# Local attention: the cosine product reads the projection's PSUM bank instead of its SBUF copy

### What is the reference?

```python
def attn_layer(x, Wqkv, qs, ksc, Wo):
    qkv = x @ Wqkv
    q, k, v = jnp.split(qkv, 3, -1)
    ...
    q = l2norm(q) * qs
    k = l2norm(k) * ksc
    freqs, scale = rotary_tables(n)
    cos, sin = (jnp.cos(freqs), jnp.sin(freqs))
    q = q * cos * scale + rotate_half(q) * sin * scale
    inv = 1.0 / scale
    k = k * cos * inv + rotate_half(k) * sin * inv
    out = local_attention(q, k, v)
    ...
    return out @ Wo
```

### Which lines change?

The cosine product takes its input from the PSUM bank that the projection wrote. It starts once the squares of its chunk are done, where it started once the copy was. TensorE writes a chunk's bank again once the cosine product of the chunk two before is done, where it did so once its squares were. ScalarE's copy no longer waits for the cosine product of the tile before, but still for the sine product, which goes on reading the copy.

```diff
                         if i >= 2:
-                            pe.wait_ge(sq_ready, 4 * k + i - 1)
+                            pe.wait_ge(scaled_cos, 4 * k + i - 1)
                         elif k:
                             pe.wait_ge(values_ready, 2 * (k - 1) + i + 1)
...
                         act.wait_ge(projected, 6 * k + i + 1)
                         if k:
-                            act.wait_ge(scaled_cos, 4 * (k - 1) + i + 1)
                             act.wait_ge(scaled_sin, 4 * (k - 1) + i + 1)
...
-                        dve.wait_ge(raw_ready, 4 * k + i + 1)
+                        dve.wait_ge(sq_ready, 4 * k + i + 1)
                         if k >= 2 and i % 2 == 0:
                             dve.wait_ge((k_turned, q_turned)[i // 2], 2 * (k - 1))
                         dve.tensor_tensor(rp[:, par, i, :].rearrange("p (h d) -> p h d", h=8),
-                                          raw[:, i, :].rearrange("p (h d) -> p h d", h=8),
+                                          proj[:, i % 2, :].rearrange("p (h d) -> p h d", h=8),
                                           tab[:, k * LD:(k + 1) * LD][:, None, :].to_broadcast([P, 8, LD]),
                                           ALU.mult).then_inc(scaled_cos, 1)
-                        dve.wait_ge(sq_ready, 4 * k + i + 1)
```

### Where does the old version spend its time?

How to read it: one execution, slowest core, us unless ns; L and a number is a source line. 1 busy time by engine, 2 the same in 40 slices (tenths; PEclk the granted TensorE clock), 3 DMA queues, 4 the chain that set the end, 5 groups by cost and what they waited for, 6 DMA issues and landing times. The chain is left out here.

```text
span 6618.3 us, 178451 instructions
## 1 busy us (share of the span) xinstructions
PE 5572.6 (84%) x75307; PEld 3144.6 (48%) x75696; DVE 4524.2 (68%) x6166; ACT 3526.8 (53%) x6654; POOL 2587.9 (39%) x1798
## 2 busy tenths in 40 slices
PE   8758998759879898988888885889889888888898
PEld 6324444223326465555555552333455555555554
DVE  4337654367748585968686765765878787868696
ACT  1223555216656565656565651556566666656565
POOL 3010000010017474747474651000666565757474
PEclk9879999869999899999999996999899999999999
DMA  0011110020103222323222222110332222223232
GB/s 12 10 46 26 26 26 7 4 49 16 16 33 79 67 73 68 76 69 76 69 72 73 69 76 59 20 17 1 89 84 62 83 65 80 70 76 76 69 76 75
DMA packets 207872, 353.84 MB, mean 53 GB/s; under 512 B 46740, under 2 KB 90644, under 8 KB 202932
## 3 DMA queue, kind: packets, MB, share of 16 engines
q1 hardware_dynamic: 205984, 338.66, 20.1%
q10 hardware_dynamic: 1080, 3.54, 0.3%
HBM read 110.68 MB, written 10.56 MB: 18 GB/s over the span
## 5 line engine op out<-in xcount | busy, mean ns | idle before, releaser
L1455 POOL TENSOR_TENSOR la_tm<-la_raw,l_tables 128x512 f32<-128x512 f32 x768 | 1146.2, 1493 | 951.8 <-ACT la_raw L1243 886.0
L939 ACT ACTIVATE ca_p<-ca_s 128x512 f32<-128x512 f32 (+3 forms) x1920 | 912.0, 533 | 931.0 <-PE ca_s L843 606.3
L962 DVE TENSOR_REDUCE ca_mx<-ca_a 128x1 f32<-128x1024 f32 (+7 forms) x1152 | 1013.1, 909 | 491.0 <-PE ca_a L843 300.3
L1121 PE MATMUL la_proj<-l_qkv,la_xs 128*128 128x512 f32 x2304 | 1194.0, 618 | 151.7 <-DMA la_xs<-l_xa 90.0
L1443 POOL TENSOR_TENSOR la_rp<-la_rp,la_tm 128x512 f32<-128x512 f32 x720 | 1032.4, 1444 | 16.2 <-DVE la_rp L1360 16.2
L1360 DVE TENSOR_TENSOR la_rp<-la_raw,l_tables 128x512 f32<-128x512 f32 x768 | 805.5, 1049 | 157.8 <-ACT la_raw L1243 157.5
L1013 POOL TENSOR_TENSOR l_tables<-l_tables,l_qk_scale 128x1024 f32<-128x1024 f32 x56 | 139.3, 2518 | 1668.7 <-ACTq L59 1181.2
L867 PE MATMUL ca_a<-ca_k,ca_q 128*128 128x512 bf16 (+3 forms) x1835 | 555.9, 368 | 224.6 <-DMA ca_q<-c_zero 85.5
L899 PE MATMUL ca_s<-ca_q,ca_k 128*128 128x512 bf16 (+3 forms) x1808 | 547.0, 351 | 53.6 <-DMA ca_q<-ca_mt 33.9
L1243 ACT ACTIVATE la_raw<-la_proj 128x512 f32<-128x512 f32 x768 | 477.8, 622 | 206.0 <-PE la_proj L1121 201.9
L1346 DVE TENSOR_TENSOR la_rp<-la_rp,la_rn 128x512 f32<-128x512 f32 x768 | 572.6, 805 | 9.1 <-ACT la_rn L1308 9.1
(11 more groups left out here) (233 smaller groups left out, 8704.3 us busy)
## 6 DMA issues: line engine op xcount, KB each, us to landing
la_vw<-l_vn SPq DMA_DIRECT2D x1152, 132.0 KB
la_vw<-l_vn SPq DMA_DIRECT2D x768, 66.0 KB
l_tables<-c_tables SPq DMA_DIRECT2D x14, 2048.0 KB, 11.3
l_qkv<-l_qkv SPq DMA_DIRECT2D x14, 1536.0 KB, 6.2
ca_q<-s_q SPq DMA_DIRECT2D x108, 128.0 KB
la_xs<-l_xa SPq DMA_DIRECT2D x384, 32.0 KB, 2.3
ca_k<-s_k SPq DMA_DIRECT2D x81, 128.0 KB
l_wo<-l_wo SPq DMA_DIRECT2D x14, 512.0 KB, 7.0
```

The costliest lines, as they stand in the source:

```text
L939: act.activation(pt[:, s % 3, h, off:GW], s_ps[:, k % 3, off:GW], ACT.Exp).then_inc(b_exp, 1)
L962: dve.tensor_reduce(mx[:, h, i, s:s + 1], a_ps[:, u % 2, 0:width], AX.X, ALU.max).then_inc(event_done, 1)
L1121: pe.matmul(proj[:, i % 2, :], xs[:, par, :], lw.qkv[:, i * GW:(i + 1) * GW], start=True, stop=True).then_inc(projected, 1)
L1455: m = pool.tensor_tensor(t, r, w.to_broadcast([P, 8, 2, LD // 2]), ALU.mult)
```

### How fast was the old version?

| what | value |
|---|---|
| median of three runs | 6599.19 us |
| lowest and highest | 6577.56 and 6606.92 us |
| the profiled execution, its time | 6620.22 us |
| the profiled execution, its span | 6618.3 us |
| granted TensorE clock, mean | 0.925 of full speed |
| busy: TensorE, VectorE, ScalarE, GpSimd | 84%, 68%, 53%, 39% |
| cosine product (line 1360), 768 times | 805.5 us busy, 1049 ns mean |
| sum of squares (line 1367), 768 times | 517.7 us busy, 674 ns mean |
| sine product on GpSimd (line 1455), 768 times | 1146.2 us busy, 1493 ns mean |
| add on GpSimd (line 1443), 720 times | 1032.4 us busy, 1444 ns mean |
| chunk copy on ScalarE (line 1243), 768 times | 477.8 us busy, 622 ns mean |

### What happened to the run time?

Run time went up by 1.1%.

The changed kernel takes 6663.89 us in the median of six runs (6645.95 to 6677.06), the kernel before 6600.78 us in the runs beside it. The ratio is 1.0106, with a 95% interval of 1.0081 to 1.013: slower by 63 us by the medians and by 70 us by the ratio. The profiled execution took 6677.06 us, with a span of 6675.2 us and a mean granted TensorE clock of 0.928, where it was 0.925. The clock does not explain the difference.

A forecast was written before the change was run, and what follows sets the result against it. The prediction took TensorE's fixed order of work to bound a step more often than VectorE. From 6599 us it added 100 us for the new wait and took back 20 us: about 6680 us, range 6570 to 6750 us.

The forecast's parts named there:

- gain of 20 us: Steps in which VectorE was late gain from two shorter cosine products between division and maximum; 20 us taken back.
- The product becomes 0.68 us, whatever GpSimd does, and VectorE is 280 us less busy: VectorE's cosine product, reading PSUM: about 0.68 us every time, from a mean of 1049 ns; 280 us less VectorE busy time.
- The relief is off the path: Most of VectorE's saved time, and of GpSimd's, falls where VectorE waits for TensorE anyway, so it shortens little.
- The strongest way to the other side: VectorE's lateness at the maximum sets most steps: 0.37 us saved twice in 192 steps, about 6457 us; faster by over 0.5%: 0.19.
- The gain lies between the division and the maximum: In steps with VectorE late, the two products after the division and before the maximum get shorter; 20 us in all.
- The new wait before chunk 4 is the cost: TensorE's projection of chunk 4 must wait for chunk 2's product, run after the division; this wait is on the path.
- 0.6 us in 168 steps, 100 us: Chunk 4, the scores and all behind come 0.6 us later, in 14 steps of each of 12 layers: 100 us.

### Why was the prediction right?

The forecast was 6680 us, made of a cost of 100 us and a gain of 20 us on 6599 us; the measured time is 6663.89 us, 63 us above the kernel before by the medians and 70 us by the ratio. Direction and main mechanism held. The gain of 20 us had the right size, but it came mostly from another place than the one named.

- **The product becomes 0.68 us, whatever GpSimd does, and VectorE is 280 us less busy.** It held: the mean is 687 ns, minimum and maximum 21 ns apart, and the products take 528.0 us for 805.5 us, 277.5 us less; VectorE as a whole is 252.4 us less busy. The prediction took this from another instruction of the kernel that reads PSUM, whose durations were within 2 ns. The Trainium skill, "SBUF — State Buffer", section "Who interferes with whom", says that a VectorE instruction with two SBUF inputs contends with a GpSimd instruction that reads SBUF, and that one with at most one SBUF input, outside the 2-port perf modes, does not. The traces agree: the product went from 674 to 1769 ns with both inputs in SBUF, and from 672 to 693 ns with one of them in PSUM.
- **The relief is off the path.** It held for the most part. With the quick products kept and the new wait made harmless, by making the product of chunk 2 ahead of the division, VectorE was 257 us less busy than before and the kernel only 0.29% quicker (ratio 0.9971, 0.9951 to 0.9992). With chunk 2 left as it was and the other three chunks reading PSUM it was 0.33% quicker (0.9967, 0.9955 to 0.998), about 20 us; the prediction had taken 20 us back. The strongest way to the other side, that VectorE sets most steps and 142 us are saved, is excluded by both.
- **The gain lies between the division and the maximum.** This is not what the traces show. Before the change, the time from a layer's first projection to its first reciprocal sums to 422.3 us over the 12 layers; in the changed kernel it is 404.6 us, with the product of chunk 2 ahead of the division 407.6 us, and with chunk 2 left as it was 412.4 us. It came from the first tile of each layer, where VectorE's adds became shorter (977 for 1182 ns in the mean) and GpSimd's sine product came in time, and not from shorter cosine products, which there took 32.7 us before and 32.8 us after. These 10 to 18 us are most of the gain; in the later steps no gain is clear of the 18 us by which the sums of two equally fast kernels differ (the one before, and the one in which only the product's start was moved behind the squares). That the size came out right is in part luck.
- **The new wait before chunk 4 is the cost.** This is the main cause of the outcome. Chunk 4's projection reuses chunk 2's PSUM bank, and with the change that bank is free only when VectorE has made chunk 2's product, which stands behind the division. TensorE, which runs its work in a fixed order, stood still there, and the scores came later. In a step of the changed kernel 2.50 us passed from the start of chunk 3 to the scores, and 1.72 us in one of the kernel that gives chunk 2 its SBUF copy and its old wait back. That kernel, all else as changed, took 6581.39 us instead of 6663.89 us. With the reads of PSUM and all the waits kept, and only the product of chunk 2 made ahead of the division, it took 6574.06 us. And the new waits added alone to the kernel before, with no product reading PSUM, made it 2.14% slower (ratio 1.0214, 1.0176 to 1.0252).
- **0.6 us in 168 steps, 100 us.** The delay was right. In the mean of these steps the first matmul of the scores (line 1201) starts 2.87 us behind chunk 3 in the changed kernel and 2.28 us before the change, 0.59 us later; chunk 4 starts 0.52 us later. The prediction read its own lines a little wrong on the way: the matmul at 5050.95, which it took for the start of the scores, is the second of two, whose first is missing from that trace, and chunk 4 starts 0.86 us behind chunk 3 and not half of 1.88 us. By the lines it showed, with chunk 4 at 5049.87 and the product's end at 5050.57, the delay would have been 0.70 us, and an undisturbed step did grow by 0.74 us (14.57 to 15.31 us). Over all steps it is less, because some wait for something else anyway: TensorE's loads waited 120 times for the exponentials before the change and 18 times after it. The intervals between reciprocals sum to 98 us more in the changed kernel than in the one with chunk 2 as before (2790.0 and 2691.7 us); by the medians the wait costs 82 us, where the prediction had 100 us.
- **What the prediction did not see.** With all the new waits and the product left in SBUF, the kernel took 6726.26 us, 62 us more than the changed one. So the quick product pays for part of the new waits: in the traces the starts of the layers are 35 us longer and the later steps 26 us. Whether it is the product's own length or GpSimd, which became quicker with it, was not separated.
- **The later start, behind the squares,** was not priced; rightly, since alone it left the time where it was (ratio 1.0, 0.9982 to 1.0018).

The 18 us by which the span outside the steps fell are what the starts of the layers gained (422.3 to 404.6 us); the other stages differ by up to 9 us in either direction and cancel out.

### What carries over to other kernels?

Letting an engine read PSUM directly, in place of a copy, makes it one of those that free the bank: ask first where that instruction stands in its engine's order, and what stands ahead of it. Here a division ahead of one product of four turned a gain of 0.3% into a loss of 1.1%, and moving that product ahead of the division brought the gain back. A large saving of busy time on an engine that waits for another is worth little; here 257 us of VectorE's time were worth about 19 us, most of it in the first step of a layer.

### What did the runs show of the hardware?

Two things were not expected. Halving the columns of the product in SBUF did not halve its time: with 256 columns from the third tile on it took 407 ns at the least but 882 ns in the mean, for 1049 ns with 512 columns before. If the least is its own work, more than half of the mean was not. And GpSimd's part of this sharing is large: when VectorE's product moved to PSUM, GpSimd's two instructions, unchanged, fell from 1493 to 1289 ns and from 1444 to 1274 ns, and GpSimd's busy time from 2587.9 to 2255.5 us, 332 us, more than VectorE's own 252 us.
